# The recurrence's score squares: small levels on 32 by 32 diagonal squares, spread out once

## The chip, the cores and the metric

The kernel runs on the 8 cores of one Trainium2 chip. Each core takes two of the 16 sequences, 512 tokens each, and the cores exchange nothing. The metric is the device time of the slowest core in microseconds. A core has TensorE (PE, with its weight loads PEld), VectorE (DVE), ScalarE (ACT), GpSimd (POOL) and SyncE (SP, which issues transfers). They run side by side and wait for one another on semaphores.

## The reference

Two layers run over x of 16 x 512 tokens of width 128. Layer 0 is a small gated attention and a mixture of experts; layer 1 is an RWKV6 attention and a feed-forward part in quantised numbers. Each is added to x. The change touches the RWKV6 recurrence alone, 4 heads with 128 key and 32 value channels:

```python
def step(h, xs):
    qi, ki, vi, wi = xs
    kv = ki[..., :, None] * vi[..., None, :]
    oi = jnp.einsum('bhk,bhkv->bhv', qi, h + u[None, :, :, None] * kv)
    h = h * jnp.exp(wi)[..., None] + kv
    return (h, oi)
```

So query i sees key j of an earlier token with the product of all the decays between them, and its own key with the bonus u.

## The kernel before

The phase `rwkv_phase` works on U = 2 sequences, each cut into T = 4 chunks of C = 128 tokens, with H = 4 heads: 16 squares of 128 by 128 scores per sequence (keys on partitions, queries on columns). The scores are built by halving. In `LEVELS`, h = 1, 2, 4, ..., 64; at level l the queries in the later half of each block of 2h tokens meet the keys in the earlier half. Between levels `q` and `k` are scaled in place by the running products of the decays, so that one plain product of k and q gives the scores of that level's blocks.

Four engines take part, in an order written out by hand: `in_order` runs each engine's `core(u, s)` for s = 0, 1, ..., and within each s sequence 0 and then sequence 1.

- PE, s = 0 (line 1096): the near pairs, token pairs (2n, 2n+1) and each token with itself, as 16 products of 128 by 128 of `uk` and `uq` in all four PSUM banks of the sequence. From s = 2 on, level l = s - 1: 16 full products for h = 2 to 16 (line 1114), and for h = 32 and 64 the needed blocks alone (line 1119). Before each it waits for `merged[u]`, the emptied banks, and for the scalings `k_scaled` and `q_scaled`; a keep-warm matmul stands ahead of it (line 82). In this form each fp32 product of 128 by 128 shows as two records.
- DVE, s = 0 (line 1363): four multiplies of a bank by the mask `near` into the score matrix `S`. Then per level and sequence the scalings of q (line 1377) and k (line 1378), which wait for the level's products and for `total_ready`, and for h = 2, 4, 8 a masked copy from all four banks to `S` (line 1385).
- GpSimd (line 985): per level and sequence the product of neighbouring decays, which waits for both scalings. Before that the 8 multiplies that make `uk` (line 978).
- ScalarE (line 1263): for h = 16, 32, 64 copies of the blocks to `S`.

After the last level k is transposed (line 1129), states are built (lines 1139 to 1399) and outputs made from `S` and the states (lines 1150, 1152). The buffer `own` holds the bonus factors for `uq` and `uk`; DVE makes it at the phase's start (line 1295), and the mask `near` (line 1290).

## Time and profile before

| | us |
|---|---|
| median of 3 runs (lowest, highest) | 315.89 (311.36, 323.42) |
| the profiled execution | 313.01 |
| its span, slowest core | 311.2 |
| spans of all cores | 299.4 to 311.2 |
| PE busy | 268.3 (86%) |
| DVE busy | 197.2 (63%) |
| ScalarE busy | 124.3 (40%) |
| GpSimd busy | 83.6 (27%) |

Busy is the sum of the times in which an engine executes something; where one engine waits for another, only the timeline and the list of waits tell it. The recurrence (near pairs to the last level) lies between 189 and 248 us of the slowest core. All cores run the same program; their spans differ by data-dependent work ahead of this phase.

### The profile page before, as it was taken

How to read it: one execution, taken by the hardware profiler on the slowest of the kernel's cores; microseconds unless marked ns; L12 is line 12 of the kernel's file. 1: busy time of each engine (PE TensorE's matmuls, PEld its weight loads, DVE VectorE, ACT ScalarE, POOL GpSimd, SP SyncE). 2: the span in 40 equal slices, each digit the busy share in tenths (PEclk: the TensorE clock that was granted, in tenths of full speed). 3: DMA queues.
4: the chain of work that ended last, by engine and by line, in shares of the span. 5: the costliest groups of instructions: out<-in, count | busy, mean ns of one | idle time of the engine just before them, and what ended most of it. 6: DMA issues, size and time to landing. Idle time of an engine off the chain costs nothing. (4 is left out here: it accounts for less than half of the span.)

```text
span 311.2 us, 4854 instructions; the slowest of 8 cores (299.4 to 311.2 us)
## 1 busy us (share of the span) xinstructions
PE 268.3 (86%) x1777; PEld 203.9 (66%) x1777; DVE 197.2 (63%) x320; ACT 124.3 (40%) x277; POOL 83.6 (27%) x79
## 2 busy tenths in 40 slices
PE   7799885997889999998959999598998999879476
PEld 2243544997889888945217577597997895545254
DVE  0496586345455966304579925969898834588993
ACT  2445270223423323223786898200014516345341
POOL 2000005365466666311000591242312300000400
PEclk9989978699799999999996999879999999999989
DMA  7999133011011111050000000000000000000001
GB/s 188 278 340 345 30 88 76 25 44 40 22 50 37 35 44 36 25 144 11 0 0 1 0 0 2 0 2 0 2 0 2 2 2 2 1 1 0 0 14 56
DMA packets 8615, 15.13 MB, mean 49 GB/s; under 512 B 1424, under 2 KB 6000, under 8 KB 8592
## 3 DMA queue, kind: packets, MB, share of 16 engines
q1 hardware_dynamic: 6064, 11.28, 12.2%
q0 software_dynamic: 1472, 3.02, 3.1%
q10 hardware_dynamic: 1056, 0.52, 0.6%
q8 instruction: 15, 0.25, 0.3%
q14 instruction: 8, 0.07, 0.1%
HBM read 12.26 MB, written 2.56 MB: 48 GB/s over the span
## 5 line engine op out<-in xcount | busy, mean ns | idle before, releaser
L719 DVE TENSOR_TENSOR moe_h<-moe_b,moe_silu 128x512 f32<-128x512 f32 x23 | 15.8, 687 | 35.7 <-issue 18.4
L594 POOL DMA_INDIRECT moe_picked<-moe_rows_dram,moe_token x23 | 24.1, 1046 | 52.8 <-DVE moe_token L684 46.8
L1114 PE MATMUL l1a_quad<-l1a_q,l1a_k 128*128 128x128 f32 x256 | 32.8, 292 | 3.4 <-DVE l1a_k L1378 3.4
L1114 PEld LDWEIGHTS l1a_quad<-l1a_q,l1a_k 128*128 128x128 f32 x256 | 32.0, 207 | 3.8 <-DVE l1a_k L1378 3.6
L604 POOL DMA_INDIRECT moe_back_dram<-moe_y_rows,moe_dest x23 | 23.7, 1030 | 30.7 <-ACT moe_y_rows L855 28.9
L782 PE MATMUL moe_b<-moe_picked_t,moe_staged 128*128 128x128 f32 x184 | 27.0, 293 | 5.3 <-ACT moe_picked_t L848 3.4
L782 PEld LDWEIGHTS moe_b<-moe_picked_t,moe_staged 128*128 128x128 f32 x184 | 24.2, 205 | 7.0 <-ACT moe_picked_t L848 3.9
L985 POOL TENSOR_TENSOR l1a_decay<-l1a_decay 128x1024 f32<-128x1024 f32 (+6 forms) x14 | 16.0, 1141 | 43.9 <-DVE l1a_k L1378 43.9
L799 PE MATMUL moe_y<-moe_weights,moe_h 128*128 x184 | 25.7, 285 | 2.0 <-ACT moe_y_rows L855 1.7
L790 PE MATMUL moe_b<-moe_picked_t,moe_staged 128*128 128x128 f32 x184 | 26.1, 288 | 0.0
L799 PEld LDWEIGHTS moe_y<-moe_weights,moe_h 128*128 128x128 f32 x184 | 23.2, 198 | 3.0 <-issue 2.9
L1263 ACT ACTIVATE l1a_S<-l1a_quad 16x256 f32<-16x256 f32 (+2 forms) x14 | 7.4, 528 | 42.3 <-PE l1a_quad L1114 37.7
L790 PEld LDWEIGHTS moe_b<-moe_picked_t,moe_staged 128*128 128x128 f32 x184 | 24.2, 205 | 0.0
L860 ACT ACTIVATE moe_silu<-moe_b 128x512 f32<-128x512 f32 x23 | 13.7, 596 | 23.4 <-PE moe_b L782 13.2
L978 POOL TENSOR_TENSOR l1a_work<-l1a_k,l1a_own 128x512 f32<-128x512 f32 x8 | 13.3, 1701 | 29.2 <-ACT l1a_k L1226 29.2
L1377 DVE TENSOR_TENSOR l1a_q<-l1a_q,l1a_decay 128x1024 f32<-128x1024 f32 x14 | 17.2, 1226 | 5.8 <-PE l1a_quad L1114 5.8
L1378 DVE TENSOR_TENSOR l1a_k<-l1a_k,l1a_decay 128x1024 f32<-128x1024 f32 x14 | 19.2, 1370 | 0.0
L1008 PE MATMUL l1a_quad<-l1a_z_parts,l_parts 128*128 128x512 f32 x48 | 14.4, 462 | 3.8 <-DVE l1a_z_parts L1313 3.8
L708 DVE COPY moe_staged<-moe_weights 128x1024 f32 x23 | 16.4, 715 | 1.8 <-issue 0.8
L855 ACT ACTIVATE moe_y_rows<-moe_y 128x128 f32<-128x128 f32 x23 | 6.3, 276 | 27.7 <-PE moe_y L799 19.3
L1008 PEld LDWEIGHTS l1a_quad<-l1a_z_parts,l_parts 128*128 128x128 f32 x48 | 10.6, 226 | 8.8 <-DVE l1a_z_parts L1313 4.6
L1540 POOL TENSOR_TENSOR ffn_h<-ffn_v,ffn_scale 128x704 f32<-128x704 f32 x2 | 3.4, 1678 | 43.7 <-DVE ffn_v L195 43.7
(280 smaller groups left out, 514.8 us busy)
## 6 DMA issues: line engine op xcount, KB each, us to landing
moe_weights<-in_moe_weights SPq DMA_DIRECT2D x8, 768.0 KB, 13.8
l_wide<-in_l_wide SPq DMA_DIRECT2D x1, 856.5 KB, 21.8
x<-in_x SPq DMA_DIRECT2D x2, 256.0 KB, 4.1
moe_rows_dram<-moe_rows SPq DMA_DIRECT2D x2, 256.0 KB, 3.7
moe_back<-moe_back_dram SPq DMA_DIRECT2D x2, 256.0 KB, 4.1
moe_back<-moe_back_dram ACTq DMA_DIRECT2D x2, 256.0 KB, 4.7
out_x<-x SPq DMA_DIRECT2D x4, 128.0 KB, 1.8
masks<-in_c_masks SPq DMA_DIRECT2D x1, 448.0 KB, 20.5
```

The source lines that it names most:

```text
L594: pool.indirect_dma_start(out=picked[:, b, :], out_offset=None, in_=rows_dram, in_offset=bass.IndirectOffsetOnAxis(ap=token[:, b:b + 1], a ...
L604: pool.indirect_dma_start(out=back_dram, out_offset=bass.IndirectOffsetOnAxis(ap=dest[:, b:b + 1], axis=0), in_=y_rows[:, b, :], in_offset ...
L708: nc.vector.tensor_copy(staged[:, b % 2, :], wf[:, bass.ds(offset, 2 * F)]).then_inc(weights_staged, 1)
L719: TT(h[:, b % 2, :], b3[b % 2][:], silu[:, b % 2, :], ALU.mult).then_inc(h_ready, 1)
L782: last = mm(b1[q % 2][:, c * P:(c + 1) * P], staged[:, q % 2, SILU_W + c * P:SILU_W + (c + 1) * P], picked_t[:, q % 2, :], start=True, sto ...
L790: last = mm(b3[q % 2][:, c * P:(c + 1) * P], staged[:, q % 2, UP_W + c * P:UP_W + (c + 1) * P], picked_t[:, q % 2, :], start=True, stop=True)
L799: last = mm(y_bank[:, 0:P], h[:, b % 2, c * P:(c + 1) * P], wf[:, bass.ds(offsets[b] + (DOWN_W + c * P), P)], start=(c == 0), stop=(c == F ...
L985: nc.gpsimd.tensor_tensor(total[:, :, 0], total[:, :, 0], total[:, :, 1], ALU.mult).then_inc(total_ready[u], 1)
L1008: last = mm(bank, weights[wk], z_parts(zk), start=(n == 0), stop=(n == 2))
L1114: last = mm(product, k[:, u, t, j, :], q[:, u, t, j, :], start=True, stop=True)
L1377: TT(qh, qh, broadcast(total[:, :, 0], 2, h), ALU.mult).then_inc(q_scaled[u], 1)
L1378: TT(kh, kh, broadcast(total[:, :, 1], 2, h), ALU.mult).then_inc(k_scaled[u], 1)
```

## The change

The near pairs and the levels h = 2, 4, 8 and 16 are computed on the diagonal squares of 32 by 32 alone: 64 small products of one sequence in one PSUM bank (16 score squares side by side, 32 columns each, the four diagonal squares on the four groups of 32 partitions). The bank changes from level to level (`level_bank`), so that a product waits for the merge two levels back. DVE merges into a compact tile `squares` (which lies in the buffer `own`, free by then): one multiply for the near pairs, and masked copies of 256 instead of 1024 elements a partition. The masks shrink to 4 levels of 32 columns. GpSimd clears `S`, and after the last masked merge ScalarE spreads the squares to the diagonal of `S` in four copies. GpSimd also makes the bonus factors in `own`.

```diff
--- before.py
+++ after.py
@@ -32,6 +32,9 @@
 H, DK, DV = 4, 128, 32
 C = 128
 LEVELS = [1, 2, 4, 8, 16, 32, 64]
+MASKED = 4
+SQ = 32
+NSQ = C // SQ
 MIX, LR = 5, 64
 
 I = 352
@@ -55,8 +58,9 @@
     eye = np.eye(P, dtype=np.float32)
     mean = np.full((P, P), 1.0 / P, np.float32)
     group = np.kron(np.eye(16), np.full((8, 8), 1.0 / 8)).astype(np.float32)
-    j, i = np.arange(C)[:, None], np.arange(C)[None, :]
-    masks = [((i // h) % 2 == 1) & (i // (2 * h) == j // (2 * h)) & ((j // h) % 2 == 0) for h in LEVELS]
+    j, i = np.arange(C)[:, None] % SQ, np.arange(SQ)[None, :]
+    masks = [((i // h) % 2 == 1) & (i // (2 * h) == j // (2 * h)) & ((j // h) % 2 == 0) for h in LEVELS[:MASKED]]
+    masks[0] |= i == j
     masks = np.stack(masks, 1).astype(np.int32)
     first = np.broadcast_to(np.arange(E, 0, -1, dtype=np.float32), (P, E))
     p = np.arange(P, dtype=np.float32)
@@ -215,7 +219,7 @@
         eps = sb("eps", [P, 1])
         ones = sb("ones", [P, N])
         l0 = sb("l0_weights", [P, 5 * P + 11])
-        masks = sb("masks", [P, len(LEVELS), C], I32)
+        masks = sb("masks", [P, MASKED, SQ], I32)
         l1 = {s: sb(f"l1_{s}", shape) for s, shape in (("wide", [P, L1_WIDE]), ("rank", [LR, H * DK + P]), ("mix", [32, P]))}
         w_ffn = sb("w_ffn", [P, NW, QB])
         w_in, w_down = sb("w_in", [P, 2, I]), sb("w_down", [P, 3, P])
@@ -914,7 +917,10 @@
         q, k, decay, uq, S = (sb(s, [P, U, T, H, C]) for s in ("q", "k", "decay", "uq", "S"))
 
         uk = work[:].rearrange("p a u n -> p (a u n)").rearrange("p (u t h c) -> p u t h c", u=U, t=T, h=H)
-        own, near = sb("own", [P, 2, H, C]), sb("near", [P, C])
+        own = sb("own", [P, 2, H, C])
+
+        squares = own[:].rearrange("p o h c -> p (o h c)").rearrange("p (u g c) -> p u g c", u=U, c=SQ)
+        scores = lambda u: S[:, u, :, :, :].rearrange("p t h c -> p (t h) c")
         v = sb("v", [P, U, T, P])
         lowrank_parts = sb("lowrank_parts", [2 * LR, U, N], F32R)
         state = sb("state", [P, U, T - 1, H, DV])
@@ -935,8 +941,9 @@
             return flat(t, u).rearrange("p (n two h) -> p n two h", two=2, h=h)
 
 
-        BLOCKWISE = [l for l, h in enumerate(LEVELS) if h >= 16]
-        MASKED = len(LEVELS) - len(BLOCKWISE)
+        BLOCKWISE = len(LEVELS) - MASKED
+        level_bank = [1, 2, 3, 1, 2, 3, 0]
+        product = lambda u, l, n=SQ: quad[u][:].rearrange("p b c -> p (b c)")[:, level_bank[l] * N:level_bank[l] * N + TH * n].rearrange("p (g c) -> p g c", c=n)
 
         prepared = named("prepared")
         centered_ready, square_ready, var_ready, log_ready, rstd_ready = (
@@ -946,7 +953,7 @@
         x5_ready, x5_biased = sem("x5"), sem("x5_biased")
         mix_scaled, mix_ready = sem("mix_scaled"), sem("mix")
         r_mm, q_ready, uq_ready, k_mm, k_ready = sem("r_mm"), sem("q"), sem("uq"), sem("k_mm"), sem("k")
-        uk_ready, own_ready, near_ready = sem("uk"), named("own"), named("near")
+        uk_ready, own_ready, cleared, spread_out = sem("uk"), named("own"), sem("cleared"), sem("spread_out")
         wA_mm, wA_ready, wB_mm, exp_ready, decay_ready = sem("wA_mm"), sem("wA"), sem("wB_mm"), sem("exp"), sem("decay")
         v_mm, v_ready, gA_mm, gA_ready, gB_mm, g_ready, silu_ready = (
             sem(s) for s in ("v_mm", "v", "gA_mm", "gA", "gB_mm", "g", "silu"))
@@ -969,6 +976,12 @@
         def _(pool):
 
             nc.gpsimd.memset(own[:], 1.0).then_inc(own_ready, 1)
+            pool.wait_ge(l1_loaded, LOADED)
+            pool.wait_ge(own_ready, 1)
+            for j in range(H):
+                for odd in range(2):
+                    mine = own[:, odd, j, :].rearrange("p (n two) -> p n two", two=2)[:, :, odd]
+                    nc.gpsimd.tensor_tensor(mine, mine, bonus[:, j:j + 1].broadcast_to([P, C // 2]), ALU.mult).then_inc(own_ready, 1)
             pool.wait_ge(own_ready, 1 + 2 * H)
             for u in range(U):
                 for j in range(H):
@@ -977,6 +990,9 @@
                         pool.wait_ge(mix_ready[w], MIX)
                     nc.gpsimd.tensor_tensor(uk[:, u, :, j, :], k[:, u, :, j, :], broadcast(own[:, 1, j, :], 1, T),
                                             ALU.mult).then_inc(uk_ready[u], 1)
+            for u in range(U):
+                pool.wait_ge(v_mm[u], 1)
+                nc.gpsimd.memset(scores(u), 0.0).then_inc(cleared[u], 1)
             for l, h in enumerate(LEVELS):
                 for u in range(U):
                     pool.wait_ge(q_scaled[u], l + 1)
@@ -1079,50 +1095,49 @@
                     pe.wait_ge(exp_ready[u], 3)
                     mm(B[0], gB, lowrank[:, u, :], start=True, stop=True).then_inc(gB_mm[u], 1)
 
+            def square_products(u, l, keys, queries):
+
+                for g in range(TH):
+                    for n in range(NSQ):
+                        own_square = slice(n * SQ, (n + 1) * SQ)
+                        last = mm(product(u, l)[own_square, g, :], keys[:, u, g // H, g % H, own_square],
+                                  queries[:, u, g // H, g % H, own_square], start=True, stop=True)
+                return last
+
             def core(u, s):
                 B = bank[u]
                 if s == 0:
 
-                    for n, t in enumerate([*range(1, T), 0]):
-                        if n == 0:
-                            pe.wait_ge(uq_ready[u], H)
-                            pe.wait_ge(uk_ready[u], H)
-                            pe.wait_ge(exp_ready[u], 4)
-                        elif n == 1:
-                            pe.wait_ge(v_ready[u], 1)
-                        elif n == 3:
-                            pe.wait_ge(g_ready[u], 1)
-                        for j in range(H):
-                            last = mm(B[t][:, j * C:(j + 1) * C], uk[:, u, t, j, :], uq[:, u, t, j, :], start=True, stop=True)
-                        last.then_inc(near_mm[u], 1)
+                    pe.wait_ge(uq_ready[u], H)
+                    pe.wait_ge(uk_ready[u], H)
+                    pe.wait_ge(exp_ready[u], 4)
+                    square_products(u, 0, uk, uq).then_inc(near_mm[u], 1)
                 elif 2 <= s <= NL:
                     l, h = s - 1, LEVELS[s - 1]
 
-                    if l <= MASKED:
-                        pe.wait_ge(merged[u], l)
-                    else:
-                        pe.wait_ge(copied[u], l - MASKED)
-                    if h != 16:
+                    if l == 1:
+                        pe.wait_ge(v_ready[u], 1)
+                        pe.wait_ge(gA_ready[u], 1)
+                        pe.wait_ge(g_ready[u], 1)
+                    elif l >= 3:
+                        pe.wait_ge(merged[u], l - 2)
+                    if l < NL - 1:
                         keep_warm(nc, B[0][:, 0:N // 4], x[:, 0:N // 4], 1)
                     pe.wait_ge(k_scaled[u], l)
                     pe.wait_ge(q_scaled[u], l)
-                    for t in range(T):
-                        for j in range(H):
-                            product = B[t][:, j * C:(j + 1) * C]
-                            if h < 32:
-
-                                last = mm(product, k[:, u, t, j, :], q[:, u, t, j, :], start=True, stop=True)
-                            else:
-
-                                for n in range(64 // h):
-                                    keys, queries = slice(2 * n * h, (2 * n + 1) * h), slice((2 * n + 1) * h, (2 * n + 2) * h)
-                                    last = mm(product[keys, queries], k[:, u, t, j, keys], q[:, u, t, j, queries],
-                                              start=True, stop=True)
-                    last.then_inc(level_mm[u], 1)
+                    if h <= SQ // 2:
+                        square_products(u, l, k, q).then_inc(level_mm[u], 1)
+                    else:
+                        for g in range(TH):
+                            for n in range(64 // h):
+                                keys, queries = slice(2 * n * h, (2 * n + 1) * h), slice((2 * n + 1) * h, (2 * n + 2) * h)
+                                last = mm(product(u, l, h)[keys, g, :], k[:, u, g // H, g % H, keys],
+                                          q[:, u, g // H, g % H, queries], start=True, stop=True)
+                        last.then_inc(level_mm[u], 1)
                 elif s == NL + 1:
 
                     pe.wait_ge(k_scaled[u], NL)
-                    pe.wait_ge(copied[u], len(BLOCKWISE))
+                    pe.wait_ge(copied[u], BLOCKWISE)
                     pe.wait_ge(merged[u], MASKED)
                     for t in range(T - 1):
                         for j in range(H):
@@ -1255,12 +1270,19 @@
                 if 1 <= s <= NL and s - 1 >= MASKED:
 
                     l, h = s - 1, LEVELS[s - 1]
+                    if l == MASKED:
+                        act.wait_ge(cleared[u], 1)
+                        act.wait_ge(merged[u], MASKED)
+                        for n in range(NSQ):
+                            own_square = slice(n * SQ, (n + 1) * SQ)
+                            last = A(scores(u)[own_square, :, own_square], squares[own_square, u], ACT.Copy)
+                        last.then_inc(spread_out[u], 1)
                     act.wait_ge(level_mm[u], l)
-                    act.wait_ge(merged[u], MASKED)
-                    scores = S[:, u, :, :, :].rearrange("p t h c -> p (t h) c")
+                    act.wait_ge(spread_out[u], 1)
                     for n in range(64 // h):
                         keys, queries = slice(2 * n * h, (2 * n + 1) * h), slice((2 * n + 1) * h, (2 * n + 2) * h)
-                        last = A(scores[keys, :, queries], products[u][keys, :, queries], ACT.Copy)
+                        part = product(u, l, h)[keys] if h >= SQ else product(u, l)[keys, :, h:2 * h]
+                        last = A(scores(u)[keys, :, queries], part, ACT.Copy)
                     last.then_inc(copied[u], 1)
                 elif s == NL + 1:
                     for t in range(T - 1):
@@ -1287,12 +1309,6 @@
 
             dve.wait_ge(l1_loaded, LOADED)
             TS(half_gb[:], g_b, 0.5, None, ALU.mult).then_inc(prepared, 1)
-            TT(near[:], eye, masks[:, 0, :], ALU.add).then_inc(near_ready, 1)
-            dve.wait_ge(own_ready, 1)
-            for j in range(H):
-                for odd in range(2):
-                    mine = own[:, odd, j, :].rearrange("p (n two) -> p n two", two=2)[:, :, odd]
-                    TS(mine, mine, bonus[:, j:j + 1], None, ALU.mult).then_inc(own_ready, 1)
 
             def mix(m):
 
@@ -1357,11 +1373,11 @@
                 B = bank[u]
                 if s == 0:
 
-                    dve.wait_ge(near_ready, 1)
-                    for n, t in enumerate([*range(1, T), 0]):
-                        dve.wait_ge(near_mm[u], n + 1)
-                        last = TT(S[:, u, t, :, :], B[t].rearrange("p (h c) -> p h c", c=C), broadcast(near[:], 1, H), ALU.mult)
-                    last.then_inc(merged[u], 1)
+                    dve.wait_ge(near_mm[u], 1)
+                    for w in range(U):
+                        dve.wait_ge(uk_ready[w], H)
+                        dve.wait_ge(uq_ready[w], H)
+                    TT(squares[:, u], product(u, 0), broadcast(masks[:, 0, :], 1, TH), ALU.mult).then_inc(merged[u], 1)
                 elif s <= NL:
                     l, h = s - 1, LEVELS[s - 1]
 
@@ -1379,11 +1395,10 @@
                     if 1 <= l < MASKED:
 
                         later = lambda s: s.rearrange("p g (n two h) -> p g n two h", two=2, h=h)[:, :, :, 1, :]
-                        lower = later(S[:, u, :, :, :].rearrange("p t h c -> p (t h) c"))
                         mask = masks[:, l, :].rearrange("p (n two h) -> p n two h", two=2, h=h)[:, :, 1, :]
                         dve.wait_ge(merged[u], l)
-                        nc.vector.copy_predicated(
-                            lower, broadcast(mask, 1, TH), later(products[u])).then_inc(merged[u], 1)
+                        nc.vector.copy_predicated(later(squares[:, u]), broadcast(mask, 1, TH),
+                                                  later(product(u, l))).then_inc(merged[u], 1)
                 elif s == NL + 2:
 
                     kv = lambda t: B[0][:, t * P:(t + 1) * P].rearrange("p (h v) -> p h v", v=DV)
```

PE at the near pairs and the first levels (`l1a_quad` is the four banks of a sequence, `l1a_work` holds uk). Before:

```order
L1096 MATMUL l1a_quad<-l1a_uq,l1a_work 128x128 [waits l1a_exp1,l1a_uk1,l1a_uq1]
L1096 MATMUL l1a_quad<-l1a_uq,l1a_work 128x128 x3
L1096 MATMUL l1a_quad<-l1a_uq,l1a_work 128x128 [waits l1a_v1]
L1096 MATMUL l1a_quad<-l1a_uq,l1a_work 128x128 x7
L82 MATMUL l1a_quad<-x 128x128 [waits l1a_merged0]
L1114 MATMUL l1a_quad<-l1a_q,l1a_k 128x128 [waits l1a_q_scaled0,l1a_k_scaled0]
L1114 MATMUL l1a_quad<-l1a_q,l1a_k 128x128 x15
```

With the change:

```order
L1103 MATMUL l1a_quad<-l1a_uq,l1a_work 32x32 [waits l1a_exp1,l1a_uk1,l1a_uq1]
L1103 MATMUL l1a_quad<-l1a_uq,l1a_work 32x32 x63
L86 MATMUL l1a_quad<-x 128x128 [waits l1a_g0,l1a_gA0,l1a_v0]
L1103 MATMUL l1a_quad<-l1a_q,l1a_k 32x32 [waits l1a_q_scaled0,l1a_k_scaled0]
L1103 MATMUL l1a_quad<-l1a_q,l1a_k 32x32 x63
```

Each 16 products became 64 small ones, and the wait for the merge is gone from the first levels.

GpSimd between uk and the decay products, with the change (before, the first row was followed at once by the last):

```order
L991 TENSOR_TENSOR l1a_work<-l1a_k,l1a_own 128x4x128 [waits l1a_mix1,l1a_mix0,l1a_k1] x4
L995 MEMSET l1a_S 128x2048 [waits l1a_v_mm0]
L995 MEMSET l1a_S 128x2048 [waits l1a_v_mm1]
L1001 TENSOR_TENSOR l1a_decay<-l1a_decay 128x1024 [waits l1a_k_scaled0,l1a_q_scaled0]
```

The two clears stand on GpSimd's queue ahead of the first decay product.

## Rows read from the trace of the kernel before

**Rows 1.** First line of the page: span of the slowest core.
```profile
span 311.2 us, 4854 instructions; the slowest of 8 cores (299.4 to 311.2 us)
```

**Rows 2.** Waits, 185 to 250 us: waiting engine, releaser, total us, times, longest.
```profile
ACT l1a_S L1263 <- PE l1a_quad L1114: 37.7, 2, 35.3
...
DVE l1a_q L1377 <- PE l1a_quad L1114: 5.8, 5, 2.8
```

**Rows 3.** Timeline, 189 to 208 us: start, us, engine, line, operation, [idle before].
```profile
189.26 7.41 PE L1096 MATMUL l1a_quad<-l1a_uq,l1a_work 128*128 128x128 f32 x64
...
193.11 4.87 DVE L1363 TENSOR_TENSOR l1a_S<-l1a_quad,l1a_near 128x512 f32<-128x512 f32 x8
...
197.89 1.22 DVE L1377 TENSOR_TENSOR l1a_q<-l1a_q,l1a_decay 128x1024 f32<-128x1024 f32 x1
...
200.16 1.22 DVE L1377 TENSOR_TENSOR l1a_q<-l1a_q,l1a_decay 128x1024 f32<-128x1024 f32 x1
...
200.30 6.69 PE L1114 MATMUL l1a_quad<-l1a_q,l1a_k 128*128 128x128 f32 x32 [3.40 <-DVE l1a_k L1378]
200.39 2.74 POOL L985 TENSOR_TENSOR l1a_decay<-l1a_decay 128x1024 f32<-128x1024 f32 x1 [12.43 <-DVE l1a_k L1378]
201.30 2.92 DVE L1378 TENSOR_TENSOR l1a_k<-l1a_k,l1a_decay 128x1024 f32<-128x1024 f32 x1
...
207.03 1.23 DVE L1377 TENSOR_TENSOR l1a_q<-l1a_q,l1a_decay 128x1024 f32<-128x1024 f32 x1 [2.81 <-PE l1a_quad L1114]
```

**Rows 4.** Timeline, levels of h = 2, 4 and 8 (209 to 228 us).
```profile
209.30 2.45 DVE L1385 COPY_PREDICATED l1a_S<-masks,l1a_quad 128x1024 f32<-128x1024 int32 x1
209.53 1.15 POOL L985 TENSOR_TENSOR l1a_decay<-l1a_decay 128x512 f32<-128x512 f32 x1 [3.28 <-DVE l1a_k L1378]
...
212.13 3.74 PE L1114 MATMUL l1a_quad<-l1a_q,l1a_k 128*128 128x128 f32 x32
...
218.40 1.25 DVE L1385 COPY_PREDICATED l1a_S<-masks,l1a_quad 128x1024 f32<-128x1024 int32 x1
218.62 1.16 POOL L985 TENSOR_TENSOR l1a_decay<-l1a_decay 128x256 f32<-128x256 f32 x1 [3.39 <-DVE l1a_k L1378]
...
226.76 0.69 POOL L985 TENSOR_TENSOR l1a_decay<-l1a_decay 128x128 f32<-128x128 f32 x1 [2.61 <-DVE l1a_k L1378]
```

**Rows 5.** Timeline, levels of h = 32 and 64 and the end.
```profile
235.71 1.21 PE L1119 MATMUL l1a_quad<-l1a_q,l1a_k 128*32 128x32 f32 x64
...
238.10 1.26 POOL L985 TENSOR_TENSOR l1a_decay<-l1a_decay 128x64 f32<-128x64 f32 x1 [3.47 <-DVE l1a_k L1378]
...
239.15 0.49 PE L82 MATMUL l1a_quad<-x 128*128 128x128 f32 x2
...
240.49 2.08 PE L1119 MATMUL l1a_quad<-l1a_q,l1a_k 128*64 128x64 f32 x32 [0.85 <-DVE l1a_k L1378]
...
246.23 1.26 DVE L1378 TENSOR_TENSOR l1a_k<-l1a_k,l1a_decay 128x1024 f32<-128x1024 f32 x1
...
256.09 0.44 PE L1152 MATMUL l1a_quad<-l1a_q,l1a_state 128*32 128x128 f32 x8
...
256.52 0.46 PE L1152 MATMUL l1a_quad<-l1a_q,l1a_state 128*32 128x128 f32 x8
```

**Rows 6.** Windows: stretch, length, busy (count) of PE, PEld, DVE, ACT, POOL, granted clock, DMA.
```profile
200.00:202.00 2.00, 1.70 (x8) 1.70 (x9) 2.00 (x3) 0.00 (x0) 1.61 (x1) 0.50 0.00 0
...
206.00:208.00 2.00, 2.00 (x18) 2.00 (x18) 0.97 (x1) 0.00 (x0) 0.25 (x1) 0.92 0.00 0
```

**Rows 7.** Timeline at the phase's start, 144 us.
```profile
144.45 0.95 POOL L971 MEMSET l1a_own<- 128x1024 f32 x1 [10.33 <-POOLq L519]
...
144.56 0.28 DVE L1290 TENSOR_TENSOR l1a_near<-matrices,masks 128x128 f32<-128x128 f32 x1
```

**Rows 8.** Groups by form, 190 to 285 us: busy us, mean ns, idle before.
```profile
L1263 ACT ACTIVATE l1a_S<-l1a_quad 32x512 f32<-32x512 f32 x4 | 2.4, 588 | 1.0 <-PE l1a_quad L1119 0.9
```

**Rows 9.** DMA queues of the page: packets, MB, share of 16 engines.
```profile
q8 instruction: 15, 0.25, 0.3%
```

1 line of the change is left out of this document (removed).

## Prediction

> **What bounds the kernel now.** The page first: the slowest core's span is 311.2 us [rows 1]; the profiled execution took 313.01 us, so 1.8 us lie around the span. It stands 2.9 us under the median of the three runs shown (315.89); I sum against 313.0. The change touches only the recurrence, 189 to 248 us of the timeline. The waits there [rows 2] show VectorE (DVE) waiting 5.8 us for TensorE (PE) in five places, and ScalarE idle 35 us before its first score copy. The timeline then shows what ends last. The 32 products of the near pairs keep PE 7.41 us, and DVE's eight merges run at their pace behind it, so that level 0 begins at 197.89 [rows 3]. In the levels h = 2, 4, 8, DVE does two scalings and a masked copy per sequence, PE 16 products of 3.74 us; the copy holds the bank that the next products need, so the two alternate. From h = 32 on DVE alone sets the pace. After the last scaling, which ends at 246.23 + 1.26 = 247.49 [rows 5], the change alters nothing. So: when does that scaling end now?
>
> **PE's products.** Each block of 16 products 128x128 (32 records, 3.74 us, 117 ns each [rows 4]) becomes 64 products 32x32 (128 records): the near pairs and h = 2, 4, 8, 16, for two sequences. The nearest row is h = 32: 64 records of 32x32 in 1.21 us, 18.9 ns each [rows 5]. So 128 x 18.9 = 2.42 us instead of 3.74. Bounds: from below the rate at which they overlap fully, say half of it, 1.2 us; from above no overlap. The serial price comes from two rows: 117 ns at 128 columns and 2.08/32 = 65 ns at 64 [rows 4, 5], on a line 39 ns at 32, or 5.0 us a block. I take 18.9 ns, because shape, types and source are the same. The Trainium skill, "TensorE: Matmul & The Clock Gate", section "Wait — 56ns, not 53.3ns?", says that matmuls never start closer than about 25 ns however small they are. By that, as an estimate, a block is 3.2 us, level 0 starts 1.6 us later, PE needs 3.7 us a block with its keep-warm matmul, and the sum below would be about 3 us worse, 306.6. The row of 18.9 ns speaks against it here.
>
> **Start.** Near products end at 189.26 + 2 x 2.42 = 194.1. DVE is free for them at 193.11 [rows 3]. It now does two merges instead of eight (4.87/8 = 0.61 each): the second from 194.2 to 194.85. Level 0 starts at 194.85 instead of 197.89, 3.0 earlier.
>
> **Level 0.** Unchanged work. GpSimd's product of the decays here costs DVE time: it waits for the q scaling to end (about 201.35), runs to 200.39 + 2.74 = 203.13, and the k scaling recorded as 2.92 us instead of 1.22 ends 1.09 us later [rows 3]. So two such operations of DVE and GpSimd, both reading two tiles of SBUF, exclude each other. Copies from PSUM do not: at 209.53 and 226.76 GpSimd ran inside DVE's masked copy [rows 4]. The pair ends 3.0 earlier, at 201.2. Before, DVE then stood idle 2.81 us until 207.03, as PE ran the first block in 6.69 us at a granted clock of 0.50 [rows 3, 6], its lower level, after an idle stretch of 3.40 us. Now the block begins at 197.3 and is done at 199.7 (or, at the same ratio 6.69/3.74, at 201.6); DVE goes on at 201.2.
>
> **Levels 1 to 3.** The merge shrinks from 1024 to 256 elements a partition: 2.45 to about 0.65 us for h = 2, 1.25 to about 0.35 for h = 4 and 8 [rows 4] (a quarter and a little fixed). But it was GpSimd's cover. GpSimd starts 0.23 us after the copy starts and takes 1.15, 1.16 and 0.69 us [rows 4]; the next scaling must now wait for it. From one sequence to the next: two scalings 2.27, then 0.23, then 1.15 gives 3.6 us (overlap of records taken off) for h = 2 and 4, and 3.15 for h = 8. PE needs 2.42 plus 0.49 for a keep-warm matmul [rows 5], 2.9 us: covered. Walk: q of level 1 at 201.2; the second sequence's decay product (1.8 us) slips in behind it, k ends at 205.3; second sequence from 206.5; level 2 at 210.1 and 213.7; level 3 at 217.3 and 220.45; level 4 at 223.6.
>
> **Levels 4 to 6.** No merge, DVE-paced: 2.28 to 2.5 us per sequence before, mean 2.37; GpSimd slips between two scalings (its 64 elements are recorded as 1.26 us [rows 5]). Six of them: 223.6 + 14.2 = 237.8. Against 247.49 this is 9.7 us.
>
> **ScalarE.** New: four copies 32x512 per sequence, 0.59 each [rows 8], 2.4 us, before the h = 16 copies. They start when the last merge is done (219.9); with all later copies ScalarE ends near 236.0 for the second sequence, 1.8 us before the transposes want it. Cost nothing; if the spread took twice its time that cover would be gone and the transposes late by 3 us.
>
> **GpSimd.** The eight small own multiplies (some 0.4 us each) run from 145.5 to 149 and are read at 172: nothing; DVE, relieved of them, waits there anyway. Two clears of 128x2048: a memset of 1024 took 0.95 [rows 7], so 1.9 each, 188.1 to 191.9, ahead of the first decay product at 197.3. Does a clear hold DVE's gate work? DVE's 128x128 multiply ran in 0.28 us inside that memset [rows 7], so I take 0; the other bound is DVE's scalar-multiplies held until 191.9, which makes level 0 start 0.9 later. The Trainium skill, "SBUF — State Buffer", section "SBUF: two separate sides", says that any GpSimd operation shuts out a DVE operation in a 2-port mode; if the tensor-scalar work counts as such, its estimate is that 0.9. The masks' transfer is 384 KB smaller and nothing in the phase waited for it: 0.
>
> **Sum.** 9.7, less 0.3 for a second block at the lower clock (it would end at 206.8 instead of 206.5): 9.4. 313.0 - 9.4 = **303.6 us**.
>
> **Rivals.**
> - *B, GpSimd never holds DVE* in levels 1 to 3: periods 2.95, 2.65, 2.65 and no 1.8 us in level 1; the end comes near 231.7, a gain of 15.5: 297.5. Against it stands the 2.92 us row.
> - *C, PE paces part of the levels*: records at 25 to 30 ns, or the lower clock for much of the stretch, since PE is now less busy and idles 2.7 us before level 1. At full block cost 1.8 times 2.42 = 4.3 us plus keep-warm, alternating with recovery as at 206 us [rows 6], gains of 0 to 6 us: 307 to 313. Also here: PE's instructions. The queue that by its size is PE's brought 0.25 MB in 15 packets [rows 9], 70 bytes for each of PE's 2 x 1777 records; 10 blocks of 96 more record pairs are 0.13 MB, half as much again, within 45 us. A packet takes 0.003 x 16 x 311/15 = 1.0 us against 2.4 us of work in it, so I expect this hidden.
> - *D, slower: neighbouring squares do not overlap.* At h = 32 the two squares lie in partitions 0 to 31 and 64 to 95, never side by side. If adjacent 32-column strips excluded each other, or PE stayed at its lower clock throughout, a block costs 5.0 us: near pairs end at 199.3, level 0 starts at 199.9, first k at 202.2, eight blocks of 5.5 to 246.1, then 11.8: 257.9, that is 10.4 later: 323.4. It decides from 31 ns a record, where both kernels tie. Against it: the state products go to four neighbouring strips and start 8 + 8 records of 128 moving columns every 0.43 us [rows 5], 27 ns each, where the serial line gives 78.
> - *E, the change does not do what it says*, PE staying on the path at every level, is C's upper end.
>
> **Chances.** A (303.6) 0.58; B 0.12; C 0.22; D 0.08. What a measurement can tell from no change is 2%, 6.3 us. Faster by more: A, B and a quarter of C: 0.76. Within: the rest of C and a little of A: 0.16. Slower: D 0.08. The range reaches from B's end, 296.5, into C, 313, which leaves out D and little more.
>
> **What would show it.** Right: near merges at 194, 64-product blocks of 2.4 us, level 0 at 194.9, k scalings of some 1.2 us but q scalings behind a merge recorded near 2 us in levels 1 to 3, last scaling ending 9 to 10 us earlier relative to the first near product. B: those q scalings at 1.2. C: waits of DVE on PE in the levels, granted clock 0.5. D: blocks of 5 us. Wrong altogether: transposes waiting for ScalarE, or a tail that is slower after the recurrence.

## The result: 1.8% faster, with the recurrence 7 to 8 us shorter

The changed kernel took 308.66 us (median of 10 runs), the kernel before 313.30 us (10 runs beside it). The ratio is 0.982, with a 95% interval of 0.976 to 0.988: 5.7 us gained, between 3.9 and 7.4. In some executions the cores of one half of the chip run slower, whatever the kernel; the ratio leaves those out, the medians don't. The forecast was 303.6 us, a gain of 9.4 us. A second timing (e12) gave 0.9815 (0.978 to 0.985), or 5.8 us.

Below, "the recurrence" is the time from the start of the first near product to the end of the last k scaling. A profile shows it once on each of the 8 cores, so it is known better than the time of the whole; two profiles of the changed kernel still differ by 0.6 us on the mean core (49.7 and, as e12, 50.3), and a smaller difference between versions says nothing. In the one profile of the kernel before it was 57.1 to 58.2 us, mean 57.7. In the first of the changed kernel it was 48.9 to 51.1 us, mean 49.7; on the slowest core of each 58.2 and 51.1. What lies between the start of this layer and the first near product (44.0 to 44.9 us), and from the last k scaling to the end (63.6 to 63.9 us), is the same in both. So the changed stretch gained 8.0 us on the mean core (7.4 by e12) and 7.1 on the slowest.

First line of the page after, its slices of TensorE and of the granted clock, its row of the instruction queue and its group of small products:

```profile
span 306.9 us, 6784 instructions; the slowest of 8 cores (290.7 to 306.9 us)
...
PE   6898897798999998997895999467778999879476
...
PEclk9999958799999999997997899955558999999779
...
q8 instruction: 22, 0.36, 0.5%
...
L1103 PE MATMUL l1a_quad<-l1a_q,l1a_k 128*32 128x32 f32 x1024 | 17.8, 242 | 11.5 <-issue 8.5
```

A slice is 7.7 us. In slices 27 to 30, the levels, the clock is at its lower level (0.5 of 2.4 GHz); on this core it was so from 199.1 to 233.2 us. The instruction queue brings 22 packets for 15 in [rows 9]. The last row holds the surprise: beside 17.8 us of work, these products have 11.5 us of idle time before them, 8.5 of it "issue", for which the profile shows no releaser.

The waits of the recurrence after (engine, what it worked on, who released it: us in total, times, longest), against [rows 2]:

```profile
ACT l1a_S L1278 <- DVE l1a_own L1400: 23.2, 1, 23.2
PEld l1a_quad L1103 <- issue: 13.3, 15, 1.9
PE l1a_quad L1103 <- issue: 10.3, 9, 1.8
...
DVE l1a_q L1393 <- PE l1a_quad L1103: 4.2, 4, 1.5
```

VectorE waited for TensorE 5.8 us before, 4.2 us now, at another place. The timeline of the slowest core from the near products to level 1 (start, length, engine, line, operation, count, idle before it), against [rows 3]:

```profile
190.60 3.55 POOL L995 MEMSET l1a_S<- 128x2048 f32 x2
...
192.09 2.26 PE L1103 MATMUL l1a_quad<-l1a_uq,l1a_work 128*32 128x32 f32 x224
...
193.37 1.07 DVE L1368 TENSOR_SCALAR l1a_g<-l1a_silu_g,l_wide 128x512 f32<-128x512 f32 x1
...
195.59 0.49 DVE L1368 TENSOR_SCALAR l1a_g<-l1a_silu_g,l_wide 128x512 f32<-128x512 f32 x1
...
196.15 0.46 PE L1103 MATMUL l1a_quad<-l1a_uq,l1a_work 128*32 128x32 f32 x32 [1.80 <-issue]
196.52 1.28 DVE L1380 TENSOR_TENSOR l1a_own<-l1a_quad,masks 128x512 f32<-128x512 f32 x2
...
197.72 1.22 DVE L1393 TENSOR_TENSOR l1a_q<-l1a_q,l1a_decay 128x1024 f32<-128x1024 f32 x1
...
200.12 1.50 PE L1103 MATMUL l1a_quad<-l1a_q,l1a_k 128*32 128x32 f32 x93 [3.10 <-DVE l1a_k L1394]
200.22 2.74 POOL L1001 TENSOR_TENSOR l1a_decay<-l1a_decay 128x1024 f32<-128x1024 f32 x1 [6.07 <-DVE l1a_k L1394]
201.12 2.92 DVE L1394 TENSOR_TENSOR l1a_k<-l1a_k,l1a_decay 128x1024 f32<-128x1024 f32 x1
...
202.64 0.75 PE L1103 MATMUL l1a_quad<-l1a_q,l1a_k 128*32 128x32 f32 x35 [1.01 <-issue]
203.31 0.80 PE L86 MATMUL l1a_quad<-x 128*128 128x128 f32 x2
...
204.09 1.49 PE L1103 MATMUL l1a_quad<-l1a_q,l1a_k 128*32 128x32 f32 x90
...
206.69 0.76 PE L1103 MATMUL l1a_quad<-l1a_q,l1a_k 128*32 128x32 f32 x38 [1.11 <-issue]
```

The near products now take 4.5 us, halt included, not 7.41. Level 0 starts 5.63 us behind their start (5.4 to 6.2 on the eight cores), 8.63 before. Then the halts: each block of 128 records is cut in two, as 93 + 35 here, 90 + 38 next. The second part comes 1.0 us late. From one resumption to the next TensorE runs 127 or 128 matmul records (35 + 2 + 90 here) and as many weight loads. On this core that takes 3.8 to 4.1 us, with the halt, the 0.50 clock and the keep-warm matmul; on the eight cores 3.3 to 4.1 us.

On VectorE, the q scalings behind a merge are long, as forecast, and from the level with halves of 8 on VectorE waits for TensorE on this core:

```profile
211.47 0.72 DVE L1400 COPY_PREDICATED l1a_own<-masks,l1a_quad 128x256 f32<-128x256 int32 x1
211.99 1.91 DVE L1393 TENSOR_TENSOR l1a_q<-l1a_q,l1a_decay 128x1024 f32<-128x1024 f32 x1
213.83 1.21 DVE L1394 TENSOR_TENSOR l1a_k<-l1a_k,l1a_decay 128x1024 f32<-128x1024 f32 x1
...
227.16 1.23 DVE L1393 TENSOR_TENSOR l1a_q<-l1a_q,l1a_decay 128x1024 f32<-128x1024 f32 x1 [1.25 <-PE l1a_quad L1103]
```

The starts of the 14 q scalings from level 0's first, forecast and measured on two cores (from h=16 on the forecast is its mean distance of 2.37 us; core 1 is the slowest, core 4 one of those where VectorE hardly waits for TensorE):

| | level 0 | h=2 | h=4 | h=8 | h=16 | h=32 | h=64 |
|---|---|---|---|---|---|---|---|
| forecast | 0, 2.3 | 6.35, 11.65 | 15.25, 18.85 | 22.45, 25.6 | 28.75, 31.1 | 33.5, 35.9 | 38.2, 40.6 |
| core 4 | 0, 2.3 | 6.2, 10.7 | 14.3, 17.6 | 21.1, 24.6 | 27.7, 30.7 | 33.3, 35.8 | 38.2, 40.5 |
| core 1 | 0, 2.3 | 6.2, 10.7 | 14.3, 17.7 | 21.6, 25.5 | 29.4, 33.3 | 35.8, 38.3 | 40.7, 43.1 |

Each column is a level, with its two sequences. From the first scaling with halves of 8 to the second with halves of 16 the starts of core 1 lie 3.9 us apart, and it has lost 2.5 us to core 4 by the next (35.8 against 33.3).

### The profile page after: what moved, and what is told of

Read it like the earlier page. It is cut to its first block and busy times, and to the rows that moved or that the text cites. A ratio compares the mean times of both kernels' runs of the same rounds, so it can differ in the third digit from the quotient of the medians.

```text
span 306.9 us, 6784 instructions; the slowest of 8 cores (290.7 to 306.9 us)
## 1 busy us (share of the span) xinstructions
PE 254.2 (83%) x2737; PEld 187.1 (61%) x2737; DVE 189.6 (62%) x305; ACT 130.0 (42%) x285; POOL 90.3 (29%) x89
## 5 line engine op out<-in xcount | busy, mean ns | idle before, releaser
L598 POOL DMA_INDIRECT moe_picked<-moe_rows_dram,moe_token x23 | 25.1, 1093 | 55.1 <-DVE moe_token L688 49.1
L608 POOL DMA_INDIRECT moe_back_dram<-moe_y_rows,moe_dest x23 | 22.9, 996 | 27.4 <-ACT moe_y_rows L859 24.5
L786 PE MATMUL moe_b<-moe_picked_t,moe_staged 128*128 128x128 f32 x184 | 26.4, 288 | 4.7 <-ACT moe_picked_t L852 2.9
L786 PEld LDWEIGHTS moe_b<-moe_picked_t,moe_staged 128*128 128x128 f32 x184 | 23.1, 197 | 7.1 <-ACT moe_picked_t L852 3.8
L1103 PE MATMUL l1a_quad<-l1a_q,l1a_k 128*32 128x32 f32 x1024 | 17.8, 242 | 11.5 <-issue 8.5
L1001 POOL TENSOR_TENSOR l1a_decay<-l1a_decay 128x1024 f32<-128x1024 f32 (+6 forms) x14 | 16.9, 1209 | 32.5 <-DVE l1a_k L1394 32.5
L794 PE MATMUL moe_b<-moe_picked_t,moe_staged 128*128 128x128 f32 x184 | 25.0, 280 | 0.0
L1103 PEld LDWEIGHTS l1a_quad<-l1a_q,l1a_k 128*32 128x32 f32 x1024 | 15.6, 155 | 14.4 <-issue 10.6
L794 PEld LDWEIGHTS moe_b<-moe_picked_t,moe_staged 128*128 128x128 f32 x184 | 23.1, 197 | 0.0
L1393 DVE TENSOR_TENSOR l1a_q<-l1a_q,l1a_decay 128x1024 f32<-128x1024 f32 x14 | 19.5, 1396 | 4.3 <-PE l1a_quad L1103 4.2
L1394 DVE TENSOR_TENSOR l1a_k<-l1a_k,l1a_decay 128x1024 f32<-128x1024 f32 x14 | 20.9, 1491 | 0.0
L1024 PEld LDWEIGHTS l1a_quad<-l1a_z_parts,l_parts 128*128 128x128 f32 x48 | 10.7, 228 | 8.8 <-DVE l1a_z_parts L1329 4.6
L86 PE MATMUL l1a_quad<-x 128*128 128x128 f32 (+1 forms) x44 | 15.7, 458 | 0.0
```

What stands on the lines that cost most here:

```text
L86: nc.tensor.matmul(bank, rows[:, 0:P], rows, start=True, stop=True)
L598: pool.indirect_dma_start(out=picked[:, b, :], out_offset=None, in_=rows_dram, in_offset=bass.IndirectOffsetOnAxis(ap=token[:, b:b + 1], a ...
L608: pool.indirect_dma_start(out=back_dram, out_offset=bass.IndirectOffsetOnAxis(ap=dest[:, b:b + 1], axis=0), in_=y_rows[:, b, :], in_offset ...
L786: last = mm(b1[q % 2][:, c * P:(c + 1) * P], staged[:, q % 2, SILU_W + c * P:SILU_W + (c + 1) * P], picked_t[:, q % 2, :], start=True, sto ...
L794: last = mm(b3[q % 2][:, c * P:(c + 1) * P], staged[:, q % 2, UP_W + c * P:UP_W + (c + 1) * P], picked_t[:, q % 2, :], start=True, stop=True)
L1001: nc.gpsimd.tensor_tensor(total[:, :, 0], total[:, :, 0], total[:, :, 1], ALU.mult).then_inc(total_ready[u], 1)
```

## Theories

- **F, instruction supply.** TensorE halts after every 256 of its instructions (128 matmuls and 128 weight loads) because the next ones aren't there. A block of small products can't take less than the time to bring them, some 3.9 us on the slowest core, whatever its work is.
- **K, clock.** The products run at half clock (16 ns a record: 1.50 us for 93); that is what makes a block too long.
- **L, lock.** On VectorE the price is GpSimd's multiply of the decay totals: it and a multiply of VectorE from SBUF exclude one another. The small merge covers less of it.

## Experiments

All are edits of the changed kernel unless said otherwise. The kernel before took 315.2, 314.1 and 313.2 us beside the three groups (e1 to e3, e4b to e8, e9 to e12).

### e1: wider keep-warm matmuls

```diff
-    keep_warm(nc, B[0][:, 0:N // 4], x[:, 0:N // 4], 1)
+    keep_warm(nc, B[0], x[:, 0:N], 1)
```

> The changed kernel, but with the keep-warm matmul ahead of each level's products 512 instead of 128 columns wide; no instruction is added. In the changed kernel PE's blocks of 64 small products follow each other every 3.9 us in the levels h = 4 to 16, at a granted clock of 0.5, each with a gap of 1.0 to 1.2 us in its middle that the profile shows as issue. Theory F (supply of instructions): one piece of about 256 PE instructions arrives per 3.9 us whatever the clock, so the period stays at 3.9 us, DVE still waits some 4 us for PE, and only if the clock stays at 0.5 is it a few tenths longer per block because the keep-warm is 2 us then. Theory K (clock): the wider keep-warm brings the granted clock back to 1.0, records fall from 16 to 10 ns, a block with its keep-warm is 2.3 us, DVE's waits for PE in the levels go and the recurrence (first near product to last scaling, 51.1 us) ends 2 to 2.6 us earlier.

306.88 us (two runs); recurrence 48.5 to 49.8 us, mean 49.2. TensorE's timeline on the slowest core, and the window 214 to 222 us in e1 and then in the changed kernel (us, busy us and count of PE, PEld, DVE, ACT, POOL, granted clock, DMA share, GB/s):

```profile
220.18 0.63 PE L1103 MATMUL l1a_quad<-l1a_q,l1a_k 128*32 128x32 f32 x48 [1.34 <-issue]
220.74 1.12 PE L86 MATMUL l1a_quad<-x 128*128 128x512 f32 x2
221.79 0.86 PE L1103 MATMUL l1a_quad<-l1a_q,l1a_k 128*32 128x32 f32 x77
224.01 0.65 PE L1103 MATMUL l1a_quad<-l1a_q,l1a_k 128*32 128x32 f32 x51 [1.36 <-issue]
...
214.00:222.00 8.00, 5.32 (x285) 3.40 (x288) 8.00 (x8) 0.85 (x2) 2.83 (x3) 1.00 0.02 4
```

```profile
214.00:222.00 8.00, 5.71 (x255) 4.86 (x255) 7.50 (x8) 0.00 (x0) 2.22 (x2) 0.50 0.01 4
```

The clock is restored, 0.50 to 1.00, and a record takes 11 ns (0.86/77) instead of 16. But the halt grows from 1.0 to 1.36 us, and the resumptions still lie 3.8 us apart (220.18, 224.01). So most of what the clock gives, the halt takes back: running faster does not move the resumptions, which is F, and K as the cause of the long blocks falls. The clock has a small share all the same. VectorE's waits for the small products on the slowest core fell from 4.2 to 2.1 us, where F expected some 4, and the recurrence is 0.4 and 1.1 us shorter than in the two profiles of the changed kernel, where K expected 2 to 2.6.

What the halts wait for stands in the same traces, in the packets of the instruction queue. In the changed kernel on core 1 one began at 204.02 us and took 1.20 us, and the block resumed at 206.69, 1.5 us after the packet's end. The next began at 207.97, 1.3 us after that resumption, and the next block resumed at 210.69. All 72 halts in the small products of the eight cores look so: resumption 1.2 to 1.6 us after a packet's end, and in the levels the next packet 1.0 to 1.7 us after the resumption, with 0.9 to 1.4 us for the packet. Together that is the 3.3 to 4.1 us of a round, from one resumption to the next. In e1, at full clock, the three parts are the same (1.2 to 1.6, 1.0 to 1.6 and 0.9 to 1.5 us). So the next packet sets out only after the one before has come into use, and with 2.2 us of work in 256 instructions it comes too late. Core 4 has the halts too, with rounds from 3.3 us; VectorE's own pace covers them.

### e2: half of the small products

Half of the products with halves of 2 to 16 are left out, so part of the scores is missing.

```diff
-    for n in range(NSQ):
+    for n in range(NSQ if l == 0 else NSQ // 2):
```

> The changed kernel with the products of the second pair of squares left out in the levels h = 2 to 16 (scores of these levels are wrong in half of the squares): 32 small products a block, half of the instructions. Both F and K expect PE off the path: DVE's 4.2 us of waits for PE go, the q scalings from level h = 8 on follow at 3.15 us (h = 8) and 2.4 us (h = 16) instead of 3.9, and the recurrence takes 48.5 instead of 51.1 us. F expects the issue gaps in every second block only, K expects gaps unchanged in length and a gain from shorter work. The q scalings behind a merge stay recorded at 1.9 us, if GpSimd holds them (theory L); if they were long for another reason (DVE reading PSUM banks that PE writes), they would shorten.

303.55 us (one run); recurrence 48.3 to 50.1 us, mean 49.05. The halts in these levels, and VectorE's waits for the small products, are gone (F had expected one in every second block). On four cores a halt moved into the 64 records with halves of 64, where VectorE now waits 1.2 to 1.4 us. So the 0.6 us by which the mean core is shorter understate the limit. From level 0's first scaling to the end the four cores without that wait take 42.3 us. The changed kernel takes 43.8 us on the mean core in its first profile and 44.3 as e12, and 45.5 on the slowest core. F is real: it costs 1.5 to 2 us on the mean core and 3 us where it binds most.

### e3: half of the products, and no long totals

e2, with GpSimd's totals cut to 8 elements a partition in the first four levels, so that the decays are wrong too.

```diff
-    nc.gpsimd.tensor_tensor(total[:, :, 0], total[:, :, 0], total[:, :, 1], ...)
+    some = slice(0, 8) if l < 4 else slice(None)
+    nc.gpsimd.tensor_tensor(total[:, some, 0], total[:, some, 0], total[:, some, 1], ...)
```

> As the kernel with half of the products, and GpSimd's products of the decays cut to 8 elements in the levels h = 1 to 8 (wrong decays). Theory L (GpSimd's operation shuts DVE's two-input operations out): the two k scalings of 2.9 us fall to 1.2, the q scalings of 1.9 us to 1.2, and the recurrence is some 6 us shorter than with half of the products alone, 42 to 43 us, provided PE keeps up. If it is only the data dependence or PE that sets the pace, it is the same as with half of the products.

Recurrence 40.7 to 42.3 us, mean 41.7: 7.4 us less than e2. VectorE's two groups of scalings in e2 (k and q, each 14 times), and then in e3 (q and k; on e3's slowest core):

```profile
L1394 DVE TENSOR_TENSOR l1a_k<-l1a_k,l1a_decay 128x1024 f32<-128x1024 f32 x14 | 21.0, 1498 | 0.0
L1393 DVE TENSOR_TENSOR l1a_q<-l1a_q,l1a_decay 128x1024 f32<-128x1024 f32 x14 | 21.0, 1498 | 1.3 <-PE l1a_quad L1134 1.3
```

```profile
L1394 DVE TENSOR_TENSOR l1a_q<-l1a_q,l1a_decay 128x1024 f32<-128x1024 f32 x14 | 17.2, 1230 | 1.4 <-PE l1a_quad L1135 1.1 <-POOL l1a_decay L1002 0.4
L1395 DVE TENSOR_TENSOR l1a_k<-l1a_k,l1a_decay 128x1024 f32<-128x1024 f32 x14 | 17.1, 1225 | 0.0
```

The same scalings take 1.23 instead of 1.50 us each, 7.6 us over 28 of them: all of the difference. This is L, by its size the largest cost in the new recurrence that the experiments found. Not all of it is new. The same two groups on the slowest core, in the kernel before and then in the changed one:

```profile
L1378 DVE TENSOR_TENSOR l1a_k<-l1a_k,l1a_decay 128x1024 f32<-128x1024 f32 x14 | 19.2, 1370 | 0.0
L1377 DVE TENSOR_TENSOR l1a_q<-l1a_q,l1a_decay 128x1024 f32<-128x1024 f32 x14 | 17.2, 1226 | 5.8 <-PE l1a_quad L1114 5.8
```

```profile
L1394 DVE TENSOR_TENSOR l1a_k<-l1a_k,l1a_decay 128x1024 f32<-128x1024 f32 x14 | 20.9, 1491 | 0.0
L1393 DVE TENSOR_TENSOR l1a_q<-l1a_q,l1a_decay 128x1024 f32<-128x1024 f32 x14 | 19.5, 1396 | 4.3 <-PE l1a_quad L1103 4.2
```

36.4 us became 40.4 here, and on the mean core the 28 scalings grew by 4.6 us. That is what the smaller merges uncovered; the rest of the 7 us, the long k scaling of level 0 above all, was paid before.

The whole of e3 took 304.36 us (one run), hardly less than e2. The two slowest cores began the layer late (149 and 151 us, against 144 to 148 on the slowest core of the kernels before and after, e1 and e2), and their granted clock was 0.85 and 0.86, where the other six had 0.93 to 0.96: so this time says nothing on the 7 us.

### e4b: squares of 64

Half as many products, twice as large, all of them kept. Banks and waits are adapted, the squares lie in two free buffers. A first form, e4, with the squares in another buffer, gave no result.

```diff
-SQ = 32
+SQ = 64
...
-level_bank = [1, 2, 3, 1, 2, 3, 0]
+level_bank = [1, 2, 0, 2, 0, 2, 0]
...
-if h <= SQ // 2:
+if h <= 16:
```

> The changed kernel with the score products on diagonal squares of 64 by 64 instead of 32 by 32 (levels with halves of 1 to 16 and the near product), so half as many matmuls (128 records a sequence and level with the weight loads, instead of 256) and twice as many elements in each merge. Theory F (TensorE's instructions arrive no faster than 256 in some 3.9 us, which is what held the slower cores): the idle stretches of TensorE that no releaser explains disappear in the levels, and no scaling of the levels with halves of 4 to 16 starts more than 3.7 us after the one before on any core. Against it each merge grows: from 0.74 to about 1.2 us with halves of 2, from 0.42 to about 0.72 us with halves of 4 to 16, and the near merge from 0.68 to 1.25 us, 4 us over the recurrence where VectorE alone sets its end, less what the wait for GpSimd's totals covered anyway (up to 0.3 us in each, 2 us). So I expect the recurrence 48 to 52 us long (49.7 us mean in the changed kernel), 306 to 311 us in all. Rival (products of neighbouring squares of 64 do not overlap in the array and run at the half clock, 33 ns a record and not 16): a block of 64 products takes 4.2 us instead of 2.1 us, VectorE waits for TensorE at every level from halves of 2 on, recurrence 54 us, 313 us in all.

305.59 us (two runs; 306 to 311 expected), ratio 0.975 (0.965 to 0.985), which does not tell it from the changed kernel's 0.982; recurrence 49.0 to 49.9 us, mean 49.5. TensorE's timeline, and the instruction queue from 190 to 250 us:

```profile
215.53 2.09 PE L1103 MATMUL l1a_quad<-l1a_q,l1a_k 128*64 128x64 f32 x64 [1.01 <-DVE l1a_k L1396]
217.55 0.49 PE L86 MATMUL l1a_quad<-x 128*128 128x128 f32 x2
219.06 2.08 PE L1103 MATMUL l1a_quad<-l1a_q,l1a_k 128*64 128x64 f32 x64 [1.02 <-DVE l1a_k L1396]
...
q8 instruction: 7, 0.11, 0.9%
```

No halt is left; the idle time before each block is now VectorE's. The queue brought 7 packets in this stretch, against 12 in the changed kernel and 4 in the kernel before. A block's work is about as long as in the changed kernel (2.1 us, there 2.2 at half clock), with half the instructions: it is their number that makes the halts. All eight cores now keep the same distances to 0.1 us, with no scaling of the later levels 3.9 us behind another: the scatter of the changed kernel was F. The rival falls: neighbouring squares overlap, 64 matmuls in 2.08 us, 33 ns each. Merges of 512 elements (0.92 us on the mean for 0.53) cost nothing visible in the levels with halves of 4 and 8, since GpSimd's total would have held VectorE through that time anyway. They cost 1.2 us ahead of level 0, where nothing ran beside them (6.4 to 7.3 us to level 0), and 0.6 us with halves of 2.

### e5: totals by VectorE

```diff
     TT(kh, kh, broadcast(total[:, :, 1], 2, h), ALU.mult).then_inc(k_scaled[u], 1)
+    dve.wait_ge(q_scaled[u], l + 1)
+    dve.wait_ge(k_scaled[u], l + 1)
+    TT(total[:, :, 0], total[:, :, 0], total[:, :, 1], ALU.mult).then_inc(total_ready[u], 1)
```

The same multiplication is taken away from GpSimd.

> The changed kernel with the decay totals of each level multiplied by VectorE right after its two scalings, not by GpSimd; GpSimd does nothing in the recurrence. Theory L (GpSimd's multiply keeps VectorE's scalings from running): every q scaling takes 1.21 us (now 1.5 to 1.97) and every k scaling 1.21 (now 2.9 in the first two instructions); in their place VectorE runs totals of 1024, 512, 256, 128, 64 and 32 elements, about 1.2, 0.7, 0.4, 0.3, 0.2 and 0.2 us, twice. Held time now: 1.7, 0.76, 0.75, 0.3 and 0.3 us, twice, about 7.6 us; own totals 6.0 us: recurrence 1.6 us shorter where VectorE sets its end (48.0 us mean), and nothing gained on the cores where TensorE's instructions set the pace (Theory F: scalings 3.9 us apart with halves of 4 to 32). In all 307 us, 305 to 309. Rival (the scalings run as slow without GpSimd, their durations being those of the strides): recurrence 6 us longer, 314 us.

306.72 us (4 runs), ratio 0.975 (0.966 to 0.984); recurrence 49.6 to 51.7 us, mean 50.5, so 0.9 and 0.2 us longer than in the two profiles of the changed kernel, not 1.6 shorter. VectorE's rows:

```profile
L1387 DVE TENSOR_TENSOR l1a_q<-l1a_q,l1a_decay 128x1024 f32<-128x1024 f32 x14 | 17.2, 1226 | 1.6 <-PE l1a_quad L1097 1.6
...
L1391 DVE TENSOR_TENSOR l1a_decay<-l1a_decay 128x512 f32<-128x512 f32 x2 | 2.2, 1098 | 0.2
L1391 DVE TENSOR_TENSOR l1a_decay<-l1a_decay 128x256 f32<-128x256 f32 x2 | 1.3, 632 | 0.2
```

The scalings are free of the lock (1.23 us, no long one), so L holds here too. My price of the totals was wrong: 1.10 and 0.63 us for 512 and 256 elements, where I had put 0.7 and 0.4. Their seven groups make 8.1 us, where e3 puts the lock at 7.6. These two read every fourth and every eighth element, which my price left out. Moving the work to the engine that it held off gains nothing.

### e7: one square spread instead of four

Three of the four squares of each sequence are missing from the score matrix.

```diff
-    for n in range(NSQ):
+    for n in range(1):
         own_square = slice(n * SQ, (n + 1) * SQ)
```

> The changed kernel with only one of the four squares of 32 by 32 spread out into the score matrix by ScalarE (three of the four copies of each sequence, 0.6 us each, are left out). Prediction's step under test: the spreading costs nothing, since ScalarE does it beside the levels with halves of 32 and 64. Then the recurrence stays 49 to 51 us and the last scaling ends at the same distance from the first near product (within 0.4 us). Rival (the copies hold the copies of the scores out of the later levels, and so the second half of the kernel): up to 3.8 us less (2 x 3 x 0.63 us), 305 us.

306.34 us (one run); recurrence 48.8 to 51.2 us, mean 49.9. Six copies of 0.63 us are gone on each core and neither the recurrence nor what lies behind it became shorter (63.7 us from the last scaling to the end, 63.8 in the changed kernel): the spreading costs nothing.

### e8: e5 and e1 together

```diff
-    keep_warm(nc, B[0][:, 0:N // 4], x[:, 0:N // 4], 1)
+    keep_warm(nc, B[0], x[:, 0:N], 1)
```

> The kernel of e5 (totals by VectorE) with keep-warm products of 512 columns instead of 128 in the levels, as in e1. The two together: theory F says that the clock adds little, as in e1 (recurrence 49.2 us against 49.7), and that TensorE's instruction stream, not VectorE, sets the pace on the slower cores with VectorE freed from GpSimd; 305 to 308 us, at most 1 us below e5. Rival (with VectorE no longer held, the half clock is what binds next): 2 to 3 us below e5, 303 to 304 us.

Three of its four runs took 313 to 321 us and one 306.26, so its time is no comparison. By the profile the recurrence was 49.8 to 51.2 us, mean 50.4, against 50.5 in e5. The wider matmuls give nothing here.

### e9: squares of 64, near merges behind level 0

e4b, and VectorE scales level 0 of a sequence before it merges that sequence's near products.

```diff
-    TT(squares(u), product(u, 0), broadcast(masks[:, 0, :], 1, TH), ALU.mult).then_inc(merged[u], 1)
...
     TT(kh, kh, broadcast(total[:, :, 1], 2, h), ALU.mult).then_inc(k_scaled[u], 1)
+    if l == 0:
+        dve.wait_ge(near_mm[u], 1)
...
+        TT(squares(u), product(u, 0), broadcast(masks[:, 0, :], 1, TH), ALU.mult).then_inc(merged[u], 1)
```

> The kernel of e4b (squares of 64) with the near merge of each sequence moved on VectorE from ahead of both sequences' level-0 scalings to behind that sequence's own level-0 scalings. Theory L in its strict form (GpSimd's multiply and VectorE's multiplies from SBUF exclude one another, so that their times add up, while an instruction of VectorE that reads a product from PSUM runs beside GpSimd): the first total, 1.75 us of its own, then lies beside a merge of 1.22 us and not in the middle of the other sequence's scalings; the first q scaling starts 2.4 us sooner after the first near product (4.6 us, bounded by the decay's exponentials, instead of 7.0), the scalings behind it keep their distances of 10.7 to 11.3 us to level 2 and so on, and the recurrence shrinks from 49.5 to 47.1 us on the mean. In all 303.2 us, 302 to 305. Rival (the merge in its new place is not covered, it only moves): the first scalings start 2.4 us sooner and level 1 starts 2.4 us later, no gain, 305.6 us.

304.47 us (7 runs), ratio 0.972 (0.968 to 0.975). The changed kernel, beside it as e12, had 0.9815 (0.978 to 0.985); the intervals do not touch. In the profile two cores had a granted clock of 0.87, the other six 0.93 to 0.95; on those six the recurrence was 47.3 us four times and 49.2 twice. VectorE and GpSimd on one of those cores, and then its TensorE at the end of the levels:

```profile
191.75 1.22 DVE L1392 TENSOR_TENSOR l1a_k<-l1a_k,l1a_decay 128x1024 f32<-128x1024 f32 x1
192.89 1.22 DVE L1398 TENSOR_TENSOR l1a_square<-l1a_quad,masks 128x1024 f32<-128x1024 f32 x1
194.02 2.07 DVE L1391 TENSOR_TENSOR l1a_q<-l1a_q,l1a_decay 128x1024 f32<-128x1024 f32 x1
196.01 1.22 DVE L1392 TENSOR_TENSOR l1a_k<-l1a_k,l1a_decay 128x1024 f32<-128x1024 f32 x1
...
193.11 1.89 POOL L1001 TENSOR_TENSOR l1a_decay<-l1a_decay 128x1024 f32<-128x1024 f32 x1 [4.86 <-DVE l1a_k L1392]
...
226.90 5.46 PE L1136 MATMUL l1a_quad<-l1a_q,l1a_k 128*64 128x64 f32 x64 [1.48 <-DVE l1a_k L1392]
```

GpSimd's 1.89 us (193.11 to 195.00) begin inside the merge, which reads PSUM and is not slowed (1.22). What is left of them holds the q scaling back, 2.07 instead of 1.22. Then the k scaling is free at once, 1.22 where it was 2.92. The strict form of L holds here: two multiplies from SBUF on the two engines add up, and the one that reads PSUM lies beside GpSimd for nothing. Level 0 starts 2.6 us sooner (4.2 to 4.8 us), since it no longer waits for the near products, and 0.5 of that is lost by level 2. The rival, by which the merge only moves, expected all of it to be lost. The cores with 49.2 us have one long record: 64 matmuls in 5.46 us, elsewhere twice 2.05, so a halt of some 1.4 us within them.

### e10: the same move with squares of 32

```diff
-    TT(squares[:, u], product(u, 0), broadcast(masks[:, 0, :], 1, TH), ALU.mult).then_inc(merged[u], 1)
...
+    if l == 0:
+        dve.wait_ge(near_mm[u], 1)
...
+        TT(squares[:, u], product(u, 0), broadcast(masks[:, 0, :], 1, TH), ALU.mult).then_inc(merged[u], 1)
```

> The changed kernel (squares of 32) with the near merge of each sequence moved behind that sequence's level-0 scalings. By the strict form of theory L its two merges of 0.68 us are then covered by GpSimd's totals: 1.2 us sooner up to the level with halves of 4; behind it the cores that VectorE paces keep the gain (recurrence 48.5 us instead of 49.7 on the mean), and by theory F those that TensorE's instructions pace lose it again in part. 305 to 308.5 us. Rival (merge only moves): recurrence 49.7 us, 308 us.

306.96 us (5 runs), ratio 0.979 (0.976 to 0.983); recurrence 47.7 to 49.8 us, mean 48.8. That is 1.2 us less than the mean of the two profiles of the changed kernel (49.7 and, as e12, 50.3), as expected. Of this the time shows 0.7 us, within its scatter. Four of the eight cores still have scalings 3.6 to 4.0 us apart in the levels.

### e11: one bank instead of rotating banks

```diff
-level_bank = [1, 2, 3, 1, 2, 3, 0]
+level_bank = [1, 1, 1, 1, 2, 3, 0]
-elif l >= 3:
-    pe.wait_ge(merged[u], l - 2)
+if l >= 1:
+    pe.wait_ge(merged[u], l if l < 4 else l - 2)
```

> The changed kernel without the rotation of banks: the near product and the products of the levels with halves of 2, 4 and 8 all go to one bank, so that TensorE starts each of these blocks only when VectorE has merged the one before (0.74 us later with halves of 4, 0.42 us later with halves of 8, in each sequence). If TensorE has slack there, nothing changes (recurrence 49.7 us on the mean, 49 to 51). By theory F it has none, since each block is 2.2 us of records and a gap of 1 us: then VectorE waits for TensorE at the scalings behind these blocks, 1 to 2.3 us in all (50.7 to 52 us on the mean), 309 to 311 us in all.

307.07 us (one run; 309 to 311 expected), which says little; recurrence 50.8 to 53.0 us, mean 52.0, 2.0 us longer than the mean of the two profiles of the changed kernel. The wait on its slowest core:

```profile
DVE l1a_q L1393 <- PE l1a_quad L1103: 6.4, 6, 1.3
```

VectorE waits for TensorE at 6 scalings, already in the level with halves of 4. So rotating banks is worth 2 us in the recurrence, and TensorE has no slack in these levels with squares of 32.

### e12: the changed kernel again

No edit.

> The changed kernel itself, beside the others on this chip. Its ratio to the kernel before was 0.982 (0.976 to 0.988); the same again, 306.5 to 309.5 us; recurrence 49 to 51 us, with the pace of 3.9 us a block on at least one core. It is the measure for the versions sent with it: if it comes out at 306 us, e4b's 305.6 us was no gain over it.

307.15 us (4 runs), ratio 0.9815 (0.978 to 0.985); recurrence 49.5 to 52.0 us, mean 50.3, with single blocks 3.9 us or more apart on five cores.

## Why the prediction was right, and where it missed

The sign and the place held, and VectorE with the lock does set the pace on the cores that are not held up. The gain was 5.7 us and not 9.4, the time lies inside the stated range, and the chances were too sure: I gave 0.76 to a gain of more than 6.3 us, and 0.16 to one within it, which is what came. By the steps of the prediction:

- **PE's products, 2.42 us a block: missed, in both its parts.** It took the record of 18.9 ns from [rows 5]. Records took 10 ns at full clock (224 in 2.26 us) and 16 ns at half. Against that stands the halt of 1.0 to 1.8 us on the slowest core, which no term had. The row's products lie on two groups of partitions, the new ones on four: the prediction's serial 39 ns divided by two and by four gives 19.5 and 9.8 ns, close to both measurements (an estimate of mine, from those rows). The rule that I weighed there, from the Trainium skill, "TensorE: Matmul & The Clock Gate", section "Wait — 56ns, not 53.3ns?", of some 25 ns between matmuls at least, does not hold for these: the trace has 10 ns.
- **Start: right, in part by luck.** Forecast 5.6 us from the near products to level 0, measured 5.4 to 6.2 (5.8 on the mean; in e12 one core, with two halts in its near products, took 7.9). The merges are 0.64 us each (0.61). On the slowest core the near products ended 4.5 us behind their start and not 4.8, faster records and a halt of 1.8 us nearly cancelling, and the second merge began at 5.0 us and not 4.9, since VectorE's own gate work was late (see the clears below).
- **Level 0 and the lock: right.** The k scaling is 2.92 us as before, and the q scalings behind a merge were recorded with 1.9 to 2.1 us with halves of 2 and 4, and up to 1.7 with halves of 8, "near 2" in the forecast. e3, e5 and e9 show that it is GpSimd. The Trainium skill, "SBUF — State Buffer", section "SBUF: two separate sides", says that such a VectorE operation with two SBUF inputs and a GpSimd one that reads SBUF take an exclusive lock for the whole instruction; the trace agrees (2.92 for 1.22 us). Rival B, which had no lock, is out.
- **Levels 1 to 3, the distances of 3.6, 3.6 and 3.15 us: right where VectorE sets them** (core 4: 3.5 and 3.3, 3.5 and 3.5, twice 3.05). The second sequence of level 1 came 4.5 us behind the first, not 5.3: the forecast had left 1.2 us between a k scaling and the next q scaling, where 0.5 was enough (k's end at 208.0, q at 208.45).
- **"PE 2.9 us: covered": this step failed.** A round took 3.3 to 4.1 us, and cores fell behind by 0 to 2.6 us by h = 16. In rival C I had named the instruction supply and set it aside: a packet takes 1.0 us against 2.4 us of work in it, "so I expect this hidden". I compared the time of a transfer with the work. What bounds is the whole round: 1.0 to 1.7 us until the packet starts, 0.9 to 1.4 for it, and 1.2 to 1.6 until TensorE goes on. The packets show it, at either clock (e1), and e4b ties it to the number of instructions. The Trainium skill, "Runtime: NRT & Kernel Launch", section "Instruction fetch mechanics", says that instructions come in blocks of 16 KiB, 256 of them, and that this is mostly hidden. The unit agrees with the halts (a packet is 0.20 MB/12, one for 256 of TensorE's instructions), the hiding does not.
- **The clock's 0.3 us: too short a stretch, and a price that stays small.** The forecast had one more block at half clock; on the slowest core the levels up to halves of 16 ran so, from 199.1 to 233.2 us. e1 gave the clock back and gained 0.4 to 1.1 us on the mean core, e8 gained 0.1 over e5.
- **ScalarE nothing: right.** The copies took 0.63 us each, 0.59 forecast, and e7 shows that they cost nothing.
- **GpSimd's clears nothing: this term failed too.** The tensor-scalar of VectorE at 193.37 took 1.07 us instead of 0.49, and on every core it ended 0.3 us after the second clear (1.8 us long each, for 1.9 forecast), having taken 0.8 to 1.6 us. The chain of gate work behind it ends in the first merge, which came 4.2 to 5.0 us behind the near products, where the gate work before allowed 3.85. On the cores where the near products were not the later of the two, level 0 waited for that: by the distances of these rows 0.4 us on the slowest core, up to 0.9 on another, none on two, 0.4 on the mean (an estimate). That is the "other bound" of 0.9 that the forecast named and set aside by one short row. It had weighed there what the Trainium skill, "SBUF — State Buffer", section "SBUF: two separate sides", says: a GpSimd operation that starts first shuts out a VectorE operation in a 2-port mode for its whole length. For this tensor-scalar the trace agrees (1.07 for 0.49 us).
- **Sum.** Forecast 48.8 us of recurrence (5.6 + 42.9 + 0.3), measured 49.7 on the mean core and 51.1 on the slowest. Of the gain of 9.4 us, 3.0 was to come from the start and 6.4 from the levels. The start gave 3.0 on the slowest core and 2.8 on the mean, the levels 4.1 and 5.2. So 1.4 to 2.3 us of the missing 3.7 are in the levels. The rest is not in the recurrence, nor behind it. The point at which this layer starts scatters: on the slowest core at 144.7 us in the one profile of the kernel before, at 147.5 and 145.3 in the two of the changed kernel, and at 144.2 to 146.8 in those of e1, e2, e4b, e5, e7 and e11. That is as large as the missing rest, and so is the interval of the gain itself (3.9 to 7.4 us).

The rivals: beside A, C happened in part. Both of its signs are there, waits of VectorE on TensorE in the levels (4.2 us on the slowest core) and a granted clock of 0.5, but its cost a block, 4.3 us plus keep-warm, was too high, as a round took 3.3 to 4.1 with keep-warm. Its lower end of 307 us is 1.7 us under the result and A's 303.6 is 5 us under. D and E did not happen.

## What to carry to other kernels

Replacing few large matmuls by many small ones pays in work and costs in instructions: count 256 TensorE instructions as 3.3 to 4.1 us once there is no idle time to fetch ahead in, and prefer the square size at which work and supply meet (64 here: 128 instructions, 2.1 us of work). When a long instruction becomes short, list what it covered: here the smaller merges uncovered 4.6 us of GpSimd's totals on the mean core. Place an operation that reads PSUM where GpSimd multiplies, as e9 and e10 do. With squares of 64 (e9) the two together gained 3 us more than the change, 2.8% in all.

## What the runs showed of the hardware that I had not expected

- TensorE halts after 256 instructions in dense small work, for 1.0 to 1.8 us on the slowest core and some 0.4 us at the least, and goes on 1.2 to 1.6 us after the end of a 16 KB packet on the instruction queue. The next packet starts only 1.0 to 1.7 us after that, in the levels, so a round takes 3.3 to 4.1 us. At full clock the halt only grows (1.36 for 1.0 us). After idle time 224 pairs of records ran without one. Why the parts of a round vary between packets and cores was not tried.
- Matmuls of 128x32 squares at 32 columns, on four groups of partitions in turn, start 10 ns apart at full clock, 16 ns at half; at 64 columns, on two groups, 33 ns at full clock.
- The granted clock fell to 0.50 in the 3.10 us for which TensorE stood idle ahead of level 0, and stayed there for 34 us on the slowest core; in the middle of this, from 214 to 222 us, the records show TensorE busy for 5.71 of 8 us. With keep-warm records of 512 instead of 128 columns (e1), and with squares of 64 (e4b), it was back at 1.00 after 7 us on the slowest core.
- GpSimd's clear of 128x2048 held a tensor-scalar of VectorE until 0.3 us after its end (1.07 for 0.49 us), while the scalar-tensor-tensor ahead of it ran inside the same clear in its usual 0.69 us.
- A multiply of VectorE over strided elements costs more than its count: 1.10 us for 512 elements and 0.63 for 256, where a contiguous merge of 512 from PSUM takes 0.64.
- A masked copy of 256 elements took 0.74 and 0.72 us with halves of 2 and 0.41 to 0.43 with halves of 4 and more, the same doubling as in [rows 4].
